# One period of a DLRM tower in an order of its own on TensorE, ScalarE and VectorE

### Which function is being tuned?

```python
e = jnp.stack([tbl_0[ids[:, 0]], ..., tbl_25[ids[:, 25]]], axis=1)     # (2048, 26, 128)
combined = jnp.concatenate([dense[:, None, :], e], axis=1)             # 27 vectors a sample
interactions = jnp.einsum('bnd,bmd->bnm', combined, combined)
z = jnp.concatenate([dense, interactions[:, triu_i, triu_j]], axis=1)  # 128 + 351
h = jnp.concatenate([z, dense], axis=1)
h = jnp.maximum(h @ W_top1 + b_top1, 0.0)                              # 607 -> 512
h = jnp.maximum(h @ W_top2 + b_top2, 0.0)                              # 512 -> 256
y = h @ W_top3                                                         # 256 -> 1
```

### What does the change do?

The period of group 1 is taken out of the loop and has its own order on TensorE and ScalarE. Lookups of group 2 stand one place earlier among the product halves of tiles 0 and 1, the first of them ahead of `gram(0, 0, 0)`; rows of tile 2 are turned there too. Halves of products of tile 2 alternate with the four pieces of `layer1` of job 0, the last rows of tile 3 are turned behind `layer3`, and the products of tile 3 stand at the end of the period, with `lookup(3, 0)` next behind them. On VectorE `turn_products(1)` stands ahead of `make_table(2, 4)`. The load of `w1z` for job 0 waits for three product banks instead of four. The loop over groups 2 to 6 is as it was.

```diff
--- before.py
+++ after.py
@@ constants @@
+PENDING = 4
@@ load_w1z @@
                     sp.wait_ge(lo_ready, lo_through(NO - 1))
-                    sp.wait_ge(gram_done, 4)
+                    sp.wait_ge(gram_done, 3)
@@ lookup, on the PE @@
-                if group == 2 and u < EARLY:
-                    pe.wait_ge(lookup_copied, NO)
+                if group == 2 and u < PENDING:
+                    pe.wait_ge(lookup_copied, min(NO - 1 + u, NO))
                 elif k >= 2:
                     pe.wait_ge(lookup_copied, k - 1)
@@ block.tensor @@
+            lookup(2, 0)
             gram(0, 0, 0)
             turn_rows(1, 0)
             turn_rows(1, 1)
             gram(0, 0, 1)
-            lookup(2, 0)
+            lookup(2, 1)
             gram(0, 1, 0)
             turn_rows(1, 2)
             turn_rows(1, 3)
             gram(0, 1, 1)
-            lookup(2, 1)
+            lookup(2, 2)
             gram(1, 0, 0)
-            lookup(2, 2)
+            turn_rows(2, 0)
+            turn_rows(2, 1)
             gram(1, 0, 1)
+            lookup(2, 3)
             gram(1, 1, 0)
-            lookup(2, 3)
             gram(1, 1, 1)
 
-            for group in range(1, LAST):
+            turn_rows(2, 2)
+            lookup(2, 4)
+            for n in range(ZSLICES):
+                pairs(n, 0)
+            turn_rows(2, 3)
+            layer1(0, 0)
+            gram(2, 0, 0)
+            layer1(1, 0)
+            gram(2, 0, 1)
+            layer1(2, 0)
+            gram(2, 1, 0)
+            layer1(3, 0)
+            gram(2, 1, 1)
+            lookup(2, 5)
+            turn_rows(3, 0)
+            turn_rows(3, 1)
+            layer2(0, 0)
+            lookup(2, 6)
+            layer2(1, 0)
+            lookup(2, 7)
+            layer3(0)
+            turn_rows(3, 2)
+            turn_rows(3, 3)
+            lookup(2, 8)
+            gram(3, 0, 0)
+            gram(3, 0, 1)
+            lookup(2, 9)
+            gram(3, 1, 0)
+            gram(3, 1, 1)
+
+            for group in range(2, LAST):
...
-                if group > 1:
-                    ahead(0)
-                    turn_rows(even, 0)
...
-                else:
-                    turn_rows(even, 0)
-                    turn_rows(even, 1)
-                    ahead(4)
-                    turn_rows(even, 2)
-                    turn_rows(even, 3)
-                    for n in range(ZSLICES):
-                        pairs(n, job)
+                ahead(0)
+                turn_rows(even, 0)
...
@@ block.scalar: the copies stand in the order of the PE's results @@
             copy_products(0, 1)
+            copy_rows(2, 0)
+            copy_rows(2, 1)
             copy_products(1, 0)
             copy_products(1, 1)
...
+            copy_lookup(2, 9)
+            copy_products(3, 1)
+
+            for group in range(2, LAST):
@@ block.vector @@
             turn_products(0)
             make_table(2, 3)
+            turn_products(1)
             make_table(2, 4)
-            turn_products(1)
             make_table(2, 5)
             for group in range(1, LAST):
```

More of the change, by code:

```diff
@@ L477, in _ @@
             gram(0, 1, 1)
-            lookup(2, 1)
+            lookup(2, 2)
             gram(1, 0, 0)
-            lookup(2, 2)
+            turn_rows(2, 0)
+            turn_rows(2, 1)
             gram(1, 0, 1)
+            lookup(2, 3)
             gram(1, 1, 0)
-            lookup(2, 3)
             gram(1, 1, 1)
-            for group in range(1, LAST):
+            turn_rows(2, 2)
[28 more added lines that the diff above has]
+            for group in range(2, LAST):
                 even, odd, job = 2 * group, 2 * group + 1, group - 1
                 def ahead(u):
-                    if u < tables_of(group + 1) and not (group == 1 and u < EARLY):
+                    if u < tables_of(group + 1):
                         lookup(group + 1, u)
@@ L495, in fifth @@
                         turn_rows(tile, TGROUPS)
-                if group > 1:
-                    ahead(0)
-                    turn_rows(even, 0)
-                    pairs(0, job)
-                    ahead(1)
-                    turn_rows(even, 1)
-                    pairs(1, job)
-                    ahead(2)
-                    turn_rows(even, 2)
-                    pairs(2, job)
-                    ahead(3)
-                    turn_rows(even, 3)
-                    fifth(even)
-                    ahead(4)
-                else:
-                    turn_rows(even, 0)
[L513 to L516, removed]
-                    for n in range(ZSLICES):
-                        pairs(n, job)
+                ahead(0)
+                turn_rows(even, 0)
+                pairs(0, job)
+                ahead(1)
+                turn_rows(even, 1)
+                pairs(1, job)
+                ahead(2)
+                turn_rows(even, 2)
+                pairs(2, job)
+                ahead(3)
+                turn_rows(even, 3)
+                fifth(even)
+                ahead(4)
                 gram(even, 0, 0)
@@ L739, in _ @@
             copy_products(0, 1)
+            copy_rows(2, 0)
+            copy_rows(2, 1)
             copy_products(1, 0)
             copy_products(1, 1)
-            for u in range(EARLY):
+            for u in range(PENDING):
                 copy_lookup(2, u)
-            for group in range(1, LAST):
+            copy_rows(2, 2)
+            copy_lookup(2, 4)
+            copy_dense(2)
+            copy_dense(3)
+            for n in range(ZSLICES):
+                copy_pairs(n, 0)
+            copy_rows(2, 3)
+            relu1(0, 0)
+            relu1(1, 0)
+            copy_products(2, 0)
+            relu1(2, 0)
+            relu1(3, 0)
+            copy_products(2, 1)
+            copy_lookup(2, 5)
+            copy_rows(3, 0)
+            copy_rows(3, 1)
+            relu2(0, 0)
+            copy_lookup(2, 6)
+            relu2(1, 0)
+            copy_lookup(2, 7)
+            copy_y(0)
+            copy_rows(3, 2)
+            copy_rows(3, 3)
+            copy_lookup(2, 8)
+            copy_products(3, 0)
+            copy_lookup(2, 9)
+            copy_products(3, 1)
+            for group in range(2, LAST):
                 even, odd, job = 2 * group, 2 * group + 1, group - 1
                 def ahead(u):
-                    if u < tables_of(group + 1) and not (group == 1 and u < EARLY):
+                    if u < tables_of(group + 1):
                         copy_lookup(group + 1, u)
@@ L754, in fifth @@
                         copy_rows(tile, TGROUPS)
[L756 to L781, removed]
+                ahead(0)
+                copy_rows(even, 0)
+                copy_pairs(0, job)
+                ahead(1)
+                copy_rows(even, 1)
+                copy_pairs(1, job)
+                ahead(2)
+                copy_rows(even, 2)
+                copy_pairs(2, job)
+                copy_dense(even)
+                ahead(3)
+                copy_rows(even, 3)
+                fifth(even)
+                copy_dense(odd)
+                ahead(4)
                 relu1(0, job)
```

### Where does the old version spend its time?

How to read it: one execution, slowest core, us unless ns; L and a number is a source line. 1 busy time by engine, 2 the same in 40 slices (tenths; PEclk the granted TensorE clock), 3 DMA queues, 4 the chain that set the end, 5 groups by cost and what they waited for, 6 DMA issues and landing times.

```text
span 369.3 us, 14161 instructions
## 1 busy us (share of the span) xinstructions
PE 350.6 (95%) x6024; PEld 305.5 (83%) x6024; DVE 245.6 (67%) x1012; ACT 173.4 (47%) x333; POOL 259.2 (70%) x272
## 2 busy tenths in 40 slices
PE   7899989879899999999999999999999999999897
PEld 7677869768789988898888988899888988887686
DVE  5999985861849938597639938399467958350330
ACT  2799973354423543354523634245522635244533
POOL 5878877777777777777777777777777777777100
PEclk9999999989999999999999999999999999999999
DMA  6987722352255224452263422552152521522300
GB/s 227 377 272 190 232 79 55 65 189 53 55 186 149 60 52 109 132 152 59 55 179 89 122 58 55 181 153 57 52 170 74 165 58 52 159 51 53 108 5 2
DMA packets 25215, 42.37 MB, mean 115 GB/s; under 512 B 6072, under 2 KB 14912, under 8 KB 25152
## 3 DMA queue, kind: packets, MB, share of 16 engines
q1 hardware_dynamic: 16560, 24.14, 20.5%
q0 software_dynamic: 8448, 17.32, 18.1%
q10 hardware_dynamic: 144, 0.01, 0.0%
HBM read 41.43 MB, written 0.01 MB: 112 GB/s over the span
## 4 chain that ended last, share of the span: by engine, by line
PE 71%; POOL 16%; issue 6%; ACT 2%; DVE 2%; DMA 2%; DVEq 0%; POOLq 0%
PE lookup_ps L383 29%; POOL rows L357 16%; PE gram_ps L410 11%; PE tower_ps L442 9%; PE tower_ps L450 7%; PE rows_ps L394 5%; PE tower_ps L440 4%; PE tower_ps L457 2%; DVE one_hot L891 1%; DMA ids_all<-in_ids_wide 1%; PE tower_ps L426 1%; ACT features L651 1%; DVE part_lo L880 1%; DMA rows<-in_tbl,index 1%; PE lookup_ps L586 1%
## 5 line engine op out<-in xcount | busy, mean ns | idle before, releaser
L357 POOL DMA_INDIRECT rows<-in_tbl,index x264 | 258.4, 979 | 83.3 <-issue 78.3
L891 DVE TENSOR_SCALAR one_hot<-ids_all,row_number 128x256 fp32r<-128x256 int32 (+1 forms) x547 | 179.3, 398 | 23.1 <-PE lookup_ps L383 19.7
L383 PE MATMUL lookup_ps<-one_hot,part_hi 128*128 128x256 f32 (+1 forms) x562 | 156.2, 311 | 3.9 <-ACT features L644 1.7
L383 PE MATMUL lookup_ps<-one_hot,part_lo 128*128 128x256 f32 (+1 forms) x562 | 149.5, 299 | 0.0
L383 PEld LDWEIGHTS lookup_ps<-one_hot,part_hi 128*128 128x128 f32 x562 | 106.5, 190 | 13.4 <-ACT features L644 4.5
L902 DVE STREAM_TRANSPOSE work<-work 128x32 f32<-128x32 f32 x416 | 54.2, 193 | 89.7 <-ACT work L670 89.2
L383 PEld LDWEIGHTS lookup_ps<-one_hot,part_lo 128*128 128x128 f32 x562 | 106.8, 190 | 3.2
L644 ACT COPY features<-lookup_ps 128x256 f32<-128x256 f32 x56 | 36.7, 668 | 69.7 <-PE lookup_ps L383 69.6
L410 PEld LDWEIGHTS gram_ps<-features 128*26 128x26 f32 x4096 | 43.5, 103 | 21.9 <-issue 15.4
L410 PE MATMUL gram_ps<-features 128*26 128x26 f32 x4096 | 52.7, 191 | 4.7 <-issue 2.4
L394 PE MATMUL rows_ps<-ident,rows 128*128 128x128 f32 x264 | 37.2, 275 | 4.6 <-DMA rows<-in_tbl,index 2.8
(11 more groups left out here) (69 smaller groups left out, 169.1 us busy)
## 6 DMA issues: line engine op xcount, KB each, us to landing
ids_all<-in_ids_rows SPq DMA_DIRECT2D x56, 128.0 KB, 4.2
w1z<-in_w SPq DMA_DIRECT2D x8, 768.0 KB
rows<-in_tbl,index POOLq DMA_INDIRECT x264
ids_all<-in_ids_wide SPq DMA_DIRECT2D x10, 256.0 KB, 6.2
rows<-in_tbl SPq DMA_DIRECT2D x3, 512.0 KB, 8.2
work<-in_tbl SPq DMA_DIRECT2D x2, 640.0 KB, 6.2
dense_t<-in_dense_cols SPq DMA_DIRECT2D x8, 128.0 KB, 6.1
w1z<-in_tbl SPq DMA_DIRECT2D x1, 640.0 KB, 5.7
```

The costliest lines, as they stand in the source:

```text
L357: nc.gpsimd.indirect_dma_start(rows[:, k % RING, i, :], None, tables[(GATHERED + ONE_HOT[NO - 1:])[n]], bass.IndirectOffsetOnAxis(ap=index ...
L383: mm = nc.tensor.matmul(lookup_columns(k), part[:, c, :], one_hot_of(i), start=(c == 0 and part is part_hi[u]), stop=(c == slices[u] - 1 a ...
L891: nc.vector.tensor_scalar(one_hot_of(i), ids_of(k)[0:ROWS, :], row_number[0:ROWS, int(slices[u] != min(slices)), c:c + 1], None, ALU.is_eq ...
```

### What were the times without the change?

| | |
|---|---|
| device time, median of three (us) | 372.03 (370.0 to 373.05) |
| the profiled execution's own time (us) | 371.08 |
| its span (us) | 369.3 |
| TensorE matmul busy | 350.6 us, 95% |
| TensorE weight load busy | 305.5 us, 83% |
| GpSimd busy | 259.2 us, 70% |
| VectorE busy | 245.6 us, 67% |
| ScalarE busy | 173.4 us, 47% |
| chain that ended last, share of the span | PE 71%, POOL 16%, issue 6% |

### Did it help?

New time over old: 1.0148, so slower.

| | before | after |
|---|---|---|
| device time, median (us) | 371.46 (370.0 to 373.05, 4 runs) | 376.78 (375.51 to 378.88, 4 runs) |
| ratio to before, 95% interval | | 1.0148 (1.0082 to 1.0214) |
| the profiled execution's own time (us) | 371.08 | 376.24 |
| its span (us) | 369.3 | 374.4 |
| TensorE's mean granted clock | 0.995 | 0.982 |

The account below looks back on a forecast made before the run. TensorE was taken to bound the kernel where the change acts. A 4.8 us wait less 1.33 us gained gives 3.5 us; with 0.3 us for slices, 372.0 and 3.8 give 375.8 us, 8 in 10 between 372.5 and 378.6 us.

Parts of the forecast that it names:

- the wait at the period's end: Ahead of `lookup(3, 0)`, behind `gram(3, 1, 1)`: TensorE idles while VectorE turns products and makes the first slice, 4.8 us.
- slices made without a lead: One-hot slices that VectorE makes without a lead were claimed to add about 0.3 us.
- The gains of the change: Two TensorE waits removed: 1.45 us ahead of the first products, 1.33 us for gathers ahead of tile 3's last rows.
- the first gain: `lookup(2, 0)` fills the 1.45 us TensorE wait ahead of the first products.
- the stall ahead of `lookup(2, 4)`: `lookup(2, 4)` waits behind `turn_products(1)`, replacing waits already there; counted with the 1.45 us won earlier as nothing.
- The low clock: A clock of 0.72 may follow the new idle time, costing 1.4 us; less than even odds, not added.
- The sum: Whole kernel: 4.8 less 1.33 gives 3.5 us, about 0.3 us more for slices; 372.0 and 3.8 give 375.8 us.
- The way to the other side: Low clock at 80 us gone, 1.45 us kept, stall at the period's end half as long: 370.3 us.

Follow-up runs that it names:

- a short filling: Changed kernel with 12 more fp32 matmuls of 128x128 on TensorE ahead of `lookup(2, 4)` and 12 ahead of `lookup(3, 0)`: 376.63 us.

### Why the kernel became slower, and why the prediction held

**The main cause** is the order at the end of the first period. `gram(3, 1, 1)` is the last piece of TensorE's work there, and the next one, `lookup(3, 0)`, needs one-hot slices that VectorE makes only after it has turned those very products. TensorE waits 4.64 us, and then runs at a granted clock of 0.50, which costs 2.95 us more. With the two next tables made ahead of the turning on VectorE, and nothing else changed, the wait became 1.95 us, the clock stayed at 1.00 and the kernel took 373.5 us instead of 376.8, against 371.8 us for the kernel before.

**The second cause** has the same mechanism, earlier in the period, and by these runs it can't be told which of the two costs more. With `turn_products(1)` ahead of `make_table(2, 4)`, TensorE waits 4.40 us ahead of `lookup(2, 4)` and runs at 0.52 behind it. With that swap alone undone the kernel took 374.0 us, 2.8 us less, against the 3.3 us above, and both figures are uncertain by more than a microsecond. This stall eats what the change gains elsewhere, which is why the two kernels stand level at 115 us; the wait at the period's end then makes the difference.

**The wait at the period's end** was forecast at 4.8 us, from the ends of products and slices of tile 1 in the trace of before. It measured 4.64 us. This step was right. A further 0.3 us for slices made without a lead can't be seen by itself: behind the wait the lookup runs at the low clock, and its 3.75 us are longer than the 2.5 us that VectorE needs for eight slices.

**The gains of the change** (1.45 us ahead of the first products, 1.33 us ahead of tile 3's last rows) are real in the trace, but at 115 us the two kernels are level to 0.4 us. The prediction let the first gain and the waits that already stood there (1.66 us for a copy, 1.45 us for a gather) pay for the stall ahead of `lookup(2, 4)`, and counted the 1.33 us as kept. That was mis-sized: the 2.8 us that came back with the swap undone are the stall's net cost, where the forecast had nothing. Its own low clock, 3.77 us for a lookup that takes 1.9 us, was left out. And the gathers' part of the gain hangs on the execution: with the changed kernel's own order up to there, waits for gathers came to 0, 1.8 and 2.6 us in three executions, as GpSimd was further or less far with its gathers.

**The low clock** was the term most off. The prediction had a price of 1.4 us from a stretch at 0.72, and left it out at less than even odds. Behind the end wait it was 0.50 and cost 2.95 us; with TensorE kept at work through the wait by 34 more matmuls the same work took 4.5 us instead of 7.45, at a clock of 1.00. There was a sign in the trace of before: behind waits of 1.66 and 1.45 us between 72 and 78 us, with work between, the clock went down to 0.72, and a single wait of 4.8 us was the stronger case.

**The sum** came out near the forecast (375.8 us against 376.8, with 372.5 to 378.6 us as the range), and some of that is luck. It was counted from 372.0 us, the median of three runs; with a fourth the kernel before has 371.5 us, so 3.8 us were forecast and 5.3 us measured. Both the low clock behind the end wait (2.95 us) and the net cost of the first stall were missing. Against them stand 1.8 us of the distance at 127 us that came back by the end of the spans in these two traces, 0.8 us of it in gaps inside the products, which was not foreseen. And between "within 1%" (0.44) and "slower by over 1%" (0.51) the forecast hardly chose.

**The way to the other side** (370.3 us, with the low clock gone and the stall at the end half as long) was not taken by any of its parts: there are two stretches of low clock instead of one, and the stall had its full length. With the four pieces of products put ahead of the last two lookups, to cover the stall by TensorE's own order, the kernel took 376.2 us: the wait went, but a run of products without a lookup between them took 6.8 us instead of 4.1, and the clock fell in its gap.

What stays open is the last 1.7 us (0.3 to 2.6 by its interval) between the kernel with the tables ahead (373.5 us) and the kernel before (371.8 us). The first stall is still in it, with a wait of 3.8 us for slices and 2.6 us for gathers in its trace, and would be the first candidate, but the two edits on VectorE were not run together.

### What carries over to other kernels?

When pieces are moved on one engine, look for the last piece ahead of each hand-over: the work behind it must cover the copy and the turning that the other engine does before it serves the next piece. Here a copy of 0.5 us, a turning of 3.4 us and the first slice of 0.3 us, with the hand-overs 4.64 us, had to be covered, and nothing was there. A cheap cure can lie on the engine that serves: make what is needed next ahead of the long step that has to wait anyway (VectorE was idle for 8.1 us there). And price one wait of 4 to 5 us on TensorE with what comes behind it: here 4.64 us of idle time cost 7.6 us on the chain of waits. Before two traces are compared at the same time of the span, find something that the change doesn't touch and see whether it stands at the same time in both; here GpSimd's gathers differed by up to 4.4 us between executions.

### What did the runs show of the hardware?

- The clock fell behind single idle times of 4.40 and 4.64 us (0.52 and 0.50), and behind 1.9 us that followed a short filling and 2.80 us inside products (0.66 in both stretches). Behind an idle time of 1.95 us between lookups it stayed at 1.00. So the length of the last pause alone does not tell.
- Runs of small matmuls (128x26, each with its own weight load) are not fed without gaps: 256 of them back to back took 6.8 us with one gap of 2.80 us; in two halves with a lookup between them 4.1 us. The gaps go with the supply of instructions. TensorE's 6024 matmuls and 6024 weight loads come with 48 packets of 16 KB on the instruction queue, one for about 250 of them, and 49 packets in the kernel with 68 more fp32 matmuls. In the eight traces of this document 21 gaps of 0.3 us or more without a releaser stand inside products, fillings or the last layers, the 2.80, 2.35, 2.21 and both 1.34 us among them, and every one ends 1.2 to 1.7 us after such a packet has landed (three more, of 0.3 us and ahead of a lookup, end 0.6 to 0.8 us after one). No run changed the supply itself, so this is what the traces show together and not a tested cause.
- An fp32 matmul of 128x128 with a plain fp32 operand stands as two records of 0.116 us at full clock in these traces; 34 of them took 7.9 us.
